# Last two dense batches in an order of their own, twelve result buffers, and one late batch's statistics on ScalarE

## The chip, the cores and the metric

The kernel runs on one core of a Trainium2 chip. The time is the device time of one execution in microseconds; the number compared is the median of several executions. Five engines work side by side, each through its own list in order: TensorE (PE, with its weight loads as PEld), VectorE (DVE), ScalarE (ACT), GpSimd (POOL) and SyncE (SP, which here only issues DMAs). They wait for each other by semaphores. "us" is a microsecond.

## What is computed

An input x of 8 batches x 512 tokens x 128 channels, all in fp32, goes through one layer. First a linear attention, then a mixture of experts, each with a residual and a layer norm:

```python
x = layernorm(x + attn(x))      # attn ends in "+ x" itself, so 2x + ...
x = layernorm(x + ffn(x))

# attn: xn = layernorm(x) * gamma + beta ; q, k, v = split(xn @ w_qkv), 4 heads of 32
#   k = softmax(k, over the 512 tokens); context = k^T v ; out = (q/sqrt(32)) @ context
#   return out @ w_out + b_out + x
# ffn, 4096 tokens, 8 experts, hidden 256:
probs = softmax(xf @ w_router.T)
topw, topi = top_k(probs, 2);  topw = topw / sum(topw)
shared = (silu(xf @ sg.T) * (xf @ su.T)) @ sd.T
routed = sum over the 2 chosen experts e of topw * ((silu(xf @ Wg[e].T) * (xf @ Wu[e].T)) @ Wd[e].T)
return routed + shared
```

## The kernel before

The work has three stages. Everything is scheduled by hand: each engine's block is straight code, and what runs when is set by the order in that block and the semaphore waits.

**Dense stage, a software pipeline over batches.** A period `i` (0 to 10) treats three batches at once: the attention of batch `i`, the residual, norm and router logits of batch `i-1`, and the top-2 choice, ranks and shared expert of batch `i-2`; the shared expert's last product (`shared_down`) is of batch `i-3`. From period 8 on there is no new attention, so the engines have less to cover each other with. Periods 8, 9 and 10 are called the changeover here; their names are these.

- `attend(7)`, `residual(7)`, `first_stats/aggr/var(7)` (DVE), the inverse root by a power on POOL (`norm2`), `first_bias(7)` (DVE), `first_norm(7)` (ACT), `turn_x1(7)` (PE transposes), `x1_high` (ACT) and `x1_low` (DVE), which split fp32 into two parts, and `route(7)` (PE, router logits).
- `best_two`, `choose`, `members`, `sum_members`, `count_before` (DVE) find the two experts of a token and count; `rank` (PE) turns the counts into places; `places_and_weights` (DVE) writes each row's destination and weight. The weight needs exp of the gap of the two logits, `gap_power`, on ACT. POOL's `scatter` then writes 8 x 128 rows per batch into the expert regions in memory (`xs_dram`) by indirect DMA.
- The shared expert: `shared_gate`, `shared_up` (PE, three matmuls of 512 columns each, per half h), `silu` (ACT), `product` (DVE, gives `hid_s`), `shared_down` (PE, 16 matmul passes), `base_sum` (DVE).
- `keep_clock(6, pA)` are six matmuls without use, in period 8 before `route(7)`. The trace shows each of them as two passes.
- Batches 0 to 4 are group 0, batches 5 to 7 group 1 (`FIRST` = 5). After each group the counts become a table of tiles (`count_tiles`, `read_table`, `pack_experts`), and `store_pads` (SP) fills the ends of the regions with zero rows, 8 DMAs.

**Routed stage.** 78 tiles of 128 rows (47 of group 0, 31 of group 1), each with one expert. SP loads tile j into `xin[j % 16]`; PE transposes pairs of tiles (`turn_rows`), DVE and ACT split them (`xt_high`, `xt_low`), PE does `routed_up` (three matmuls of 512 columns), ACT silu, DVE `routed_product`, PE `turn_hidden`, ACT `copy_hT`, PE `routed_down`, DVE `weighted` into a result buffer `ysb[j % 8]`, and POOL scatters the result to `ys_dram`. A tile's `xin` buffer is loaded again only when the scatter of its result has landed, since the row numbers lie in it. Between the tiles the end sums of batches 0 to 4 are spread: `half_sum`, `whole_sum`, `last_stats`, `last_aggr`, `last_var`, with batch 0 finished there and batches 1 to 4 (`LATE`) left without the inverse root and the last norm.

**End stage.** When all results have landed, SP loads the first results and ACT the second results of batches 5, 6, 7 (256 KB each). POOL takes the inverse roots of batches 1 to 4, ACT normalises them (16 x `last_norm`), DVE does the sums and statistics of batches 5, 6, 7 one after the other, and SP stores. The last batch's norm is halved between ACT and DVE.

Of the kernel before, what the change touches and what calls it, by code (L numbers as in the profile page):

```python
# [5 lines left out]
def build(nc, x_d, small_d, bout_d, experts_d, out_d):  # L6
    F32, F32R, BF16 = mybir.dt.float32, mybir.dt.float32r, mybir.dt.bfloat16
    U32, I32 = mybir.dt.uint32, mybir.dt.int32
    ALU = mybir.AluOpType
# [31 lines left out]
    XR, YR = 16, 8  # L41
# [3 lines left out]
    with ctx:  # L45
# [31 lines left out]
        neg_half = sb("neg_half", [P, C])  # L77
        iota_e = sb("iota_e", [P, E], U32)
# [70 lines left out]
        ysb = [sb(f"ysb{i}", [P, D]) for i in range(YR)]  # L149
# [9 lines left out]
        out_sb = x_all  # L159

# [56 lines left out]
        out_stored, half_ready = sem("out_stored"), sem("half_ready")  # L217

# [32 lines left out]
        def _(sp):  # L251
# [91 lines left out]
            for b in GROUPS[1]:  # L343
                load_results(b)
            for b in range(LATE[0], B - 1):
                store_out(b)
            H1, H2 = slice(0, C // 2), slice(C // 2, C)
            sp.wait_ge(half_ready, C // 2)
            sp.dma_start(out_view[B - 1][:, H2, :], out_sb[:, B - 1, H2, :]).then_inc(out_stored, 16)
            sp.wait_ge(out_ready, C * (B - 1) + C // 2)  # L350
            sp.dma_start(out_view[B - 1][:, H1, :], out_sb[:, B - 1, H1, :]).then_inc(out_stored, 16)
            sp.wait_ge(out_stored, 16 * (B + 1))
# [3 lines left out]
        def _(pool):  # L356
            pool.memset(ident[:, :], 0.0).then_inc(ident_zero, 1)
            pool.memset(neg_half[:, :], -0.5).then_inc(bases_made, 1)
            pool.memset(share[:, :], 2.0 / P).then_inc(bases_made, 1)
# [13 lines left out]

            def scatter(a, c):
# [10 lines left out]
            pool.wait_ge(bases_made, 1)  # L385
# [27 lines left out]
            for i in range(PERIODS):  # L413
# [29 lines left out]
            for b in range(LATE[0], B):  # L443
                norm3(b)


        @block.scalar
        def _(act):
# [49 lines left out]
            for i in range(PERIODS):  # L498
                if ok(i - 3):
                    if i - 3 < B - 1:  # L500
                        silu(i - 3, 1)
# [8 lines left out]
                if i - 2 == B - 1:  # L510
                    xt_high(0)
                    silu(i - 2, 0)
                    silu(i - 2, 1)
                if ok(i - 2):
# [7 lines left out]
                if ok(i - 2) and i - 2 < B - 1:  # L522
# [34 lines left out]
            for b in GROUPS[1]:  # L557
                act.dma_start(y_in[1][:, b, :, :], ys_view[1, b]).then_inc(batch_loaded[b], 16)
            for b in range(LATE[0], B):
                for c in range(C if b < B - 1 else C // 2):  # L560
                    last_norm(b, c)


        @block.vector
        def _(dve):
# [130 lines left out]
            def places_and_weights(a):  # L696
                g = slice(a * C, (a + 1) * C)
                dve.wait_ge(den_done, a + 1)
                dve.reciprocal(rows[0][:, g, WGT], den[:, :]).then_inc(w0_done, 1)
# [7 lines left out]
                if a == B - 1:  # L707
# [3 lines left out]
                                  rank[:, :, None, :].to_broadcast([P, C, K, E]), ALU.mult).then_inc(slot_of_done, 1)  # L711
                dve.wait_ge(w0_done, a + 1)
                dve.tensor_tensor(rows[1][:, g, WGT], gap_exp[a % 2][:, :], rows[0][:, g, WGT], ALU.mult).then_inc(wgt_done, 1)
                dve.wait_ge(slot_of_done, a + 1)
# [81 lines left out]
            dve.wait_ge(bases_made, 2)  # L796
# [11 lines left out]
            for i in range(PERIODS):  # L808
# [3 lines left out]
                if ok(i):  # L812
                    key_max(i)
# [11 lines left out]
                if ok(i):  # L825
                    key_inverse(i)
# [8 lines left out]
                if i - 2 == B - 1:  # L835
                    xt_low(0)
                    base_sum(i - 3)
                    for h in range(HH):
# [470 lines left out]
```

## Time and profile before

| what | value |
|---|---|
| median of 3 runs | 265.33 us (265.33, 265.49, 263.90) |
| the profiled execution | 265.33 us, of which 263.6 us are the span from its first to its last instruction |
| TensorE, matmuls | busy 223.9 us, 85% of the span |
| VectorE | 188.5 us, 72% |
| ScalarE | 155.3 us, 59% |
| GpSimd | 168.7 us, 64% |
| dense stage and changeover | from 0 to about 123 us |
| routed stage | about 123 to 237 us |
| end stage | about 237 us to the end |

How to read it: 1.7 us lie outside the span. TensorE is the busiest engine, but its share is a mean over three stages; what an edit is worth has to be read in its own stage, from what is waited for there. All times in the rows below count from the start of the span.

### The profile page before, as it was taken

How to read it: one execution, taken by the hardware profiler on the slowest of the kernel's cores; microseconds unless marked ns; L12 is line 12 of the kernel's file. 1: busy time of each engine (PE TensorE's matmuls, PEld its weight loads, DVE VectorE, ACT ScalarE, POOL GpSimd, SP SyncE). 2: the span in 40 equal slices, each digit the busy share in tenths (PEclk: the TensorE clock that was granted, in tenths of full speed). 3: DMA queues.
4: the chain of work that ended last, by engine and by line, in shares of the span. 5: the costliest groups of instructions: out<-in, count | busy, mean ns of one | idle time of the engine just before them, and what ended most of it. 6: DMA issues, size and time to landing. Idle time of an engine off the chain costs nothing.

```text
span 263.6 us, 6148 instructions
## 1 busy us (share of the span) xinstructions
PE 223.9 (85%) x1490; PEld 193.3 (73%) x1490; DVE 188.5 (72%) x788; ACT 155.3 (59%) x363; POOL 168.7 (64%) x212
## 2 busy tenths in 40 slices
PE   7677879999999999898999999999999999990000
PEld 7455757897888887776999898999999999970000
DVE  3967689898889987776656656565656999970670
ACT  2235258778796875755666666666666667640950
POOL 3542227877878787876777766666765777668240
PEclk9999799999999999799999999999999999997555
DMA  6996102213121223374424332333326785110942
GB/s 188 330 392 142 40 0 93 73 52 92 41 92 52 82 92 113 90 189 103 118 81 108 100 96 83 94 80 89 89 52 187 209 231 139 51 36 7 296 137 80
DMA packets 42657, 30.41 MB, mean 115 GB/s; under 512 B 4824, under 2 KB 39262, under 8 KB 42624
## 3 DMA queue, kind: packets, MB, share of 16 engines
q1 hardware_dynamic: 36496, 20.77, 29.4%
q0 software_dynamic: 4544, 8.47, 9.8%
q10 hardware_dynamic: 1584, 0.79, 1.2%
q8 instruction: 14, 0.23, 0.4%
q14 instruction: 19, 0.16, 0.2%
HBM read 15.35 MB, written 13.47 MB: 109 GB/s over the span
## 4 chain that ended last, share of the span: by engine, by line
PE 48%; DVE 3%; DMA 2%; POOL 1%; issue 1%; ACT 1%; POOLq 0%; ACTq 0%; DVEq 0%
PE bank L1250 13%; PE bank L1155 7%; PE bank L1156 7%; PE bank L1157 7%; PE bank L1239 6%; PE bank L1134 3%; DMA rows<-ys_dram 2%; PE bank L1119 1%; PE bank L1125 1%; DMA ys_dram<-ysb,xin 1%; POOL ys_dram L437 1%; DVE stats L909 1%; ACT rows L476 1%; PE bank L1096 1%; DVE base L904 1%
## 5 line engine op out<-in xcount | busy, mean ns | idle before, releaser
L437 POOL DMA_INDIRECT ys_dram<-ysb,xin x78 | 76.7, 983 | 33.6 <-issue 27.8
L382 POOL DMA_INDIRECT xs_dram<-rows,pos x64 | 63.1, 987 | 22.3 <-issue 18.2
L886 DVE TENSOR_TENSOR hid_r<-bank,silu_r 128x256 f32<-128x256 f32 x78 | 32.9, 422 | 34.3 <-ACT silu_r L531 32.2
L1250 PEld LDWEIGHTS bank<-w_raw,hT 128*128 128x128 f32 x312 | 46.6, 190 | 7.1 <-issue 0.3
L1250 PE MATMUL bank<-w_raw,hT 128*128 x312 | 47.4, 274 | 0.0
L366 POOL TENSOR_TENSOR rstd<-vareps,neg_half 128x4 f32<-128x4 f32 x24 | 25.3, 1058 | 31.0 <-DVE vareps L583 14.8
L531 ACT ACTIVATE silu_r<-bank 128x256 f32<-128x256 f32 x78 | 29.9, 383 | 20.1 <-PE bank L1157 20.1
L1155 PE MATMUL bank<-w_hi,xt_hi 128*128 x78 | 37.5, 481 | 0.8 <-DVE xt_lo L776 0.8
L461 ACT ACTIVATE hT<-bank 128x256 f32<-128x256 f32 x78 | 30.0, 384 | 13.8 <-PE bank L1239 13.8
L1156 PE MATMUL bank<-w_hi,xt_lo 128*128 x78 | 31.0, 398 | 0.0
L1157 PE MATMUL bank<-w_lo,xt_hi 128*128 x78 | 30.7, 394 | 0.0
L1239 PE MATMUL bank<-ident,hid_r 128*128 128x128 f32 x156 | 29.9, 273 | 0.0
L892 DVE TENSOR_SCALAR ysb<-bank,xin 128x128 f32<-128x128 f32 x78 | 26.7, 342 | 0.9 <-PE bank L1250 0.9
L494 ACT ACTIVATE xt_hi<-bank 128x256 fp32r<-128x256 f32 x39 | 14.9, 383 | 15.2 <-PE bank L1134 13.8
L1239 PEld LDWEIGHTS bank<-ident,hid_r 128*128 128x128 f32 x156 | 19.5, 141 | 0.2 <-DVE hid_r L886 0.2
L540 ACT ACTIVATE x_all<-base,nb,rstd 128x128 f32<-128x128 f32 x30 | 12.4, 480 | 11.0 <-DVE nb L924 11.0
L1119 PEld LDWEIGHTS bank<-w_raw,hid_s 128*128 128x128 f32 x128 | 15.5, 192 | 3.2 <-issue 2.4
L1157 PEld LDWEIGHTS bank<-w_lo,xt_hi 128*128 128x128 f32 x78 | 14.7, 188 | 3.6
L776 DVE TENSOR_TENSOR xt_lo<-bank,xt_hi 128x256 fp32r<-128x256 f32 x39 | 16.5, 424 | 0.8 <-ACT xt_hi L494 0.8
L1119 PE MATMUL bank<-w_raw,hid_s 128*128 128x128 f32 x128 | 15.7, 276 | 0.1
L1155 PEld LDWEIGHTS bank<-w_hi,xt_hi 128*128 128x128 f32 x78 | 14.8, 190 | 1.0 <-issue 1.0
L1156 PEld LDWEIGHTS bank<-w_hi,xt_lo 128*128 128x128 f32 x78 | 15.0, 192 | 0.0
(157 smaller groups left out, 464.1 us busy)
## 6 DMA issues: line engine op xcount, KB each, us to landing
xin<-xs_dram SPq DMA_DIRECT2D x78, 65.0 KB, 2.4
w_raw<-experts_in SPq DMA_DIRECT2D x9, 384.0 KB, 7.1
rows<-ys_dram SPq DMA_DIRECT2D x13, 256.0 KB, 5.1
x_all<-x_in SPq DMA_DIRECT2D x8, 256.0 KB, 6.0
rows<-rows SPq DMA_DIRECT2D x8, 256.0 KB, 2.8
out<-x_all SPq DMA_DIRECT2D x7, 256.0 KB
ys_dram<-ysb,xin POOLq DMA_INDIRECT x78, 2.3
xs_dram<-pad_rows SPq DMA_DIRECT2D x16, 65.0 KB
```

The lines of the kernel that those rows point to most:

```text
L382: pool.indirect_dma_start(xs_dram[group_of(a)][:, :], bass.IndirectOffsetOnAxis(pos[a % 2][:, c, k:k + 1], 0), rows[k][:, g, :], None).the ...
L437: pool.indirect_dma_start(ys_dram[:, :], bass.IndirectOffsetOnAxis(xin[j % XR][:, IDX:IDX + 1].bitcast(U32), 0), ysb[j % YR][:, :], None, ...
L461: act.activation(dst, src, ACT.Copy).then_inc(done, 1)
L531: act.activation(silu_r[j % 2][:, :], r_gu[j % 3][:, 0:H], ACT.Silu).then_inc(rsilu_done, 1)
L886: dve.tensor_tensor(hid_r[j % 2][:, :], r_gu[j % 3][:, H:GU], silu_r[j % 2][:, :], ALU.mult).then_inc(rhid_done, 1)
L892: dve.tensor_scalar(ysb[j % YR][:, :], r_y[j % 2][:, 0:D], xin[j % XR][:, WGT:WGT + 1], None, ALU.mult)\
L1119: last = pe.matmul(py[:, c * D:(c + 1) * D], hid_s[h][:, c * P:(c + 1) * P], w_raw[:, SH, WD + h * P:WD + (h + 1) * P], start=h == 0, stop ...
L1155: pe.matmul(dst, hi, whi, start=True, stop=False)
L1156: pe.matmul(dst, lo, whi, start=False, stop=False)
L1157: pe.matmul(dst, hi, wlo, start=False, stop=True).then_inc(up_done, 1)
L1239: last = pe.transpose(r_hT[j % 2][:, h * P:(h + 1) * P], hid_r[j % 2][:, h * P:(h + 1) * P], ident[:, :])
L1250: last = pe.matmul(r_y[j % 2][:, 0:D], hT[j % 3][:, h * P:(h + 1) * P], wd, start=h == 0, stop=h == HH - 1)
```

## The change

Six things are edited together.

1. **Changeover, batch 6.** In period 8, PE does `shared_up(6, 1)` ahead of `rank(6)` and does `shared_down(6)` where `keep_clock(6)` stood. For that ACT does the two `silu(6, .)` ahead of `first_norm(7)`, and DVE does `product(6, 1)` and `product(6, 0)` directly behind `count_before(6)`. DVE's two `weights_low` go behind `x1_low(7)`, `base_sum(5)` goes ahead of `best_two(6)`.
2. **Changeover, batch 7.** PE does `shared_up(7, 1)` ahead of `rank(7)`; the wait for `shared_down(6)` is no longer there in period 9. `base_sum(6)` goes behind the products of batch 7. `read_table(1)` and `pack_experts(1)` go behind the first `xt_low`.
3. **The exp of the gap** of batches 6 and 7 becomes a power of e on POOL, between its scatters, in place of an exp on ACT.
4. **`store_pads(0)`** is issued one period earlier.
5. **Result buffers** `ysb`: twelve in place of eight; the four new ones lie in `expT`, which the dense stage no longer uses by then.
6. **End stage.** Batch 5's loads are split in halves; the sums of its halves are done apart. Its mean and variance are taken by ACT (a pass with a running sum, then a pass of squares around the mean) while DVE has batch 6. DVE normalises batches 1 and 2 while it waits for the loads. The order of norms and stores is 1, 2, 3, 4, 6, 5, 7.

```diff
-    XR, YR = 16, 8
+    XR, YR = 16, 12
-        ysb = [sb(f"ysb{i}", [P, D]) for i in range(YR)]
+        ysb = [sb(f"ysb{i}", [P, D]) for i in range(YR - C)] + [expT[:, c * D:(c + 1) * D] for c in range(C)]
...
@@ sync
-                if a == GROUPS[0][-1] + 2:
+                if a == GROUPS[0][-1] + 1:
                     store_pads(0)
...
+            sp.dma_start(y_in[0][:, FIRST, H1, :], ys_view[0, FIRST][:, H1, :]).then_inc(batch_loaded[FIRST], 16)
+            sp.dma_start(y_in[0][:, FIRST, H2, :], ys_view[0, FIRST][:, H2, :]).then_inc(rest_loaded, 16)
...
@@ gpsimd
+            def gap_power(a):
+                pool.wait_ge(gap_done, a + 1)
+                pool.wait_ge(wgt_done, a - 1)
+                pool.tensor_tensor(gap_exp[a % 2][:, :], euler[:, :], gap[a % 2][:, :], ALU.pow).then_inc(gap_exp_done, 1)
...
+                if i - 2 == B - 2:
+                    gap_power(i - 2)
                 if ok(i - 3):
                     scatter(i - 3, C - 1)
                 if ok(i - 2):
                     for c in range(C - 1):
+                        if i - 2 == B - 2 and c == C - 2:
+                            gap_power(i - 1)
                         scatter(i - 2, c)
...
@@ scalar
+                if i - 2 == B - 2:
+                    silu(i - 2, 1)
+                    silu(i - 2, 0)
...
+            for c in range(C):
+                if c % 2 == 0:
+                    act.wait_ge(res3_done, FIRST + 1 + c // 2)
+                last = act.activation(out_sb[:, FIRST, c, :], base[:, FIRST * C + c, :], ACT.Identity,
+                                      accum_out=row_sum[:, c:c + 1])
+            last.then_inc(row_sums, 1)
+            act.wait_ge(neg_mean_done, 1)
+            for c in range(C):
+                last = act.activation(out_sb[:, FIRST, c, :], base[:, FIRST * C + c, :], ACT.Square,
+                                      bias=neg_mean[:, c:c + 1], accum_out=square_sum[:, c:c + 1])
+            last.then_inc(row_sums, 1)
...
@@ vector, the end stage
+            half_sum(F, columns=H1)
+            whole_sum(F, n=F + 1, columns=H1)
+            dve.wait_ge(rest_loaded, 16 * K)
+            half_sum(F, columns=H2)
+            whole_sum(F, n=F + 2, columns=H2)
+            half_sum(F + 1)
+            whole_sum(F + 1, n=F + 3)
+            last_stats(F + 1, n=F + 3)
+            dve.wait_ge(row_sums, 1)
...
@@ tensor
-                if ok(i - 3):
+                if ok(i - 3) and i - 3 != B - 2:
                     shared_down(i - 3)
...
+                    if i - 2 >= B - 2:
+                        shared_up(i - 2, 1)
                     rank(i - 2)
...
-                if i == B:
-                    keep_clock(6, pA)
+                if i - 2 == B - 2:
+                    shared_down(i - 2)
                 if ok(i - 1):
                     route(i - 1)
```

In the lists below a line of the source, an operation, its output and inputs stand in a row; `hid_s` is the shared expert's hidden, `table` and `digits` the tile table, `slot_of` and `pos` the places, `den` and the `rows<-` rows the weights, `x_lo` is `x1_low(7)`. On VectorE in period 8, from the end of `count_before(6)` on, before:

```order
L689 TENSOR_TENSOR before<-before,member_sum 128x8
L694 TENSOR_SCALAR den<-gap_exp 128x4
L734 TENSOR_TENSOR base<-bank,rows 128x512
L699 RECIPROCAL rows<-den 128x4
L762 TENSOR_TENSOR table<-bank,tile_off 2x48
L764 TENSOR_TENSOR digits<-bank,digit 1x48
L710 TENSOR_TENSOR slot_of<-chosen,bank 128x64
L713 TENSOR_TENSOR rows<-gap_exp,rows 128x4
L718 TENSOR_REDUCE pos<-slot_of 128x8
L769 TENSOR_REDUCE packed<-digits 1x6
L722 TENSOR_TENSOR w_lo<-w_raw,w_hi 128x512 x2
L641 TENSOR_TENSOR x_lo<-bank,x_hi 128x512
```

and after:

```order
L741 TENSOR_TENSOR before<-before,member_sum 128x8
L787 TENSOR_TENSOR hid_s<-bank,silu_s 128x512 x2
L820 TENSOR_TENSOR table<-bank,tile_off 2x48
L822 TENSOR_TENSOR digits<-bank,digit 1x48
L763 TENSOR_TENSOR slot_of<-chosen,bank 128x64
L746 TENSOR_SCALAR den<-gap_exp 128x4
L750 RECIPROCAL rows<-den 128x4
L776 TENSOR_REDUCE pos<-slot_of 128x8
L769 TENSOR_TENSOR rows<-gap_exp,rows 128x4
L693 TENSOR_TENSOR x_lo<-bank,x_hi 128x512
L827 TENSOR_REDUCE packed<-digits 1x6
L780 TENSOR_TENSOR w_lo<-w_raw,w_hi 128x512 x2
```

The two products of batch 6 (`hid_s`) have moved up to the front, and the two `w_lo` from ahead of `x_lo` to behind it, which puts them ahead of the logits. On TensorE in the same period, from the transposes `turn_x1(7)` (L1029, after it L1149) to the first of the router matmuls (`router`), before:

```order
L1092 MATMUL bank<-passed,steps_w 2x48
L1029 MATMUL bank<-ident,rows 128x128 x4
L1096 MATMUL bank<-x_hi,w_hi 128x512
L1097 MATMUL bank<-x_lo,w_hi 128x512
L1098 MATMUL bank<-x_hi,w_lo 128x512
L1125 MATMUL bank<-ident 128x128 x6
L1049 MATMUL bank<-router,x_hi 128x16
```

and after:

```order
L1212 MATMUL bank<-passed,steps_w 2x48
L1149 MATMUL bank<-ident,rows 128x128 x4
L1239 MATMUL bank<-w_raw,hid_s 128x128 x8
L1169 MATMUL bank<-router,x_hi 128x16
L1170 MATMUL bank<-router,x_lo 128x8
```

The useless matmuls and one `shared_up` have left this place, and `shared_down(6)` stands in it. On VectorE in the end stage, from the first sum of batch 5 to the variance of batch 6, before:

```order
L899 TENSOR_TENSOR base<-base,rows 128x512
L904 TENSOR_TENSOR base<-base,rows 128x512
L909 BN_STATS stats<-base 128x6 x4
L915 BN_AGGR mv<-stats 128x2 x4
L920 TENSOR_SCALAR vareps<-mv 128x4
L899 TENSOR_TENSOR base<-base,rows 128x512
L904 TENSOR_TENSOR base<-base,rows 128x512
L909 BN_STATS stats<-base 128x6 x4
L924 SCALAR_TENSOR_TENSOR nb<-mv,rstd 128x4
L915 BN_AGGR mv<-stats 128x2 x4
L920 TENSOR_SCALAR vareps<-mv 128x4
```

and after:

```order
L991 TENSOR_TENSOR base<-base,rows 128x256
L996 TENSOR_TENSOR base<-base,rows 128x256
L991 TENSOR_TENSOR base<-base,rows 128x256
L996 TENSOR_TENSOR base<-base,rows 128x256
L991 TENSOR_TENSOR base<-base,rows 128x512
L996 TENSOR_TENSOR base<-base,rows 128x512
L1001 BN_STATS stats<-base 128x6 x4
L1064 TENSOR_SCALAR neg_mean<-row_sum 128x4
L1007 BN_AGGR mv<-stats 128x2 x4
L1012 TENSOR_SCALAR vareps<-mv 128x4
```

Batch 5 has four half sums and no statistics on VectorE now; `neg_mean` waits for ScalarE's sums.

## Rows read from the trace of the kernel before

**Rows 1.** The page's first line.

```profile
span 263.6 us, 6148 instructions
```

**Rows 2.** Timeline of TensorE, changeover: start, duration, engine, line, operation, [idle before <-releaser].

```profile
106.10 0.19 PE L1060 MATMUL bank<-member,tri 128*128 128x32 bf16 x1 [1.24 <-DVE before L689]
...
108.54 2.67 PE L1125 MATMUL bank<-ident 128*128 128x128 f32 x12
...
118.22 2.05 PE L1119 MATMUL bank<-w_raw,hid_s 128*128 128x128 f32 x16
...
122.91 0.49 PE L1155 MATMUL bank<-w_hi,xt_hi 128*128 x1 [0.75 <-DVE xt_lo L776]
```

**Rows 3.** Chain that ended last: start, us, what; changeover and end of routing.

```profile
114.80 0.24 PE bank L1096
...
235.48 1.33 PE bank L1250 x8
```

**Rows 4.** Half-microsecond windows: busy PE, PEld, DVE, ACT, POOL, granted clock, DMA.

```profile
107.50:108.00 0.50, 0.50 (x3) 0.42 (x2) 0.50 (x1) 0.33 (x1) 0.30 (x1) 0.57 0.04 12
...
110.50:111.00 0.50, 0.50 (x5) 0.50 (x4) 0.50 (x2) 0.16 (x1) 0.28 (x1) 0.51 0.56 124
```

**Rows 5.** Timeline of VectorE, changeover.

```profile
103.26 0.36 DVE L657 MAX8 top<-logits 128x8 f32<-128x8 f32 x4
...
105.88 0.17 DVE L689 TENSOR_TENSOR before<-before,member_sum 128x8 bf16<-128x8 bf16 x1
...
107.41 1.27 DVE L722 TENSOR_TENSOR w_lo<-w_raw,w_hi 128x512 fp32r<-128x512 f32 x2
...
112.03 0.19 DVE L648 COPY logits_lo<-bank 128x32 f32<-128x32 f32 x1 [0.54 <-PE bank L1050]
...
114.30 0.17 DVE L689 TENSOR_TENSOR before<-before,member_sum 128x8 bf16<-128x8 bf16 x1
...
118.17 0.22 DVE L694 TENSOR_SCALAR den<-gap_exp 128x4 f32<-128x4 f32 x1
...
120.31 0.69 DVE L734 TENSOR_TENSOR base<-bank,rows 128x512 f32<-128x512 f32 x1 [0.68 <-PE bank L1119]
```

**Rows 6.** Timeline of GpSimd and of SyncE's queue, changeover.

```profile
104.26 1.04 POOL L366 TENSOR_TENSOR rstd<-vareps,neg_half 128x4 f32<-128x4 f32 x1
...
109.42 1.94 SPq L317 DMA_DIRECT2D xin<-xs_dram  x4
...
129.82 1.00 POOL L437 DMA_INDIRECT ys_dram<-ysb,xin  x1 [0.30 <-issue]
```

**Rows 7.** Chain that ended last, end stage.

```profile
242.14 0.04 ACTq L556
...
242.21 4.28 DMA rows<-ys_dram
...
249.37 0.70 DVE base L899
...
255.20 1.05 POOLq L45
256.28 0.17 DVE nb L924
```

**Rows 8.** ScalarE's three loads of second results (L558), 5, 6, 7: issue to landing.

```profile
DMA to landing us min/median/max: 4.3/5.6/6.9
```

**Rows 9.** Timeline of ScalarE: an exp with a running sum; four last norms.

```profile
92.27 0.69 ACT L471 ACTIVATE expT<-bank,kneg 128x512 f32<-128x512 f32 x1 [1.04 <-DVE kneg L593]
...
92.85 0.19 ACT L471 ACTIVATION_READ_ACCUMULATOR expT<-bank,kneg 128x1 f32 x1
...
251.79 1.65 ACT L540 ACTIVATE x_all<-base,nb,rstd 128x128 f32<-128x128 f32 x4 [1.72 <-DVE nb L924]
```

**Rows 10.** Timeline of GpSimd, end stage: inverse roots beside an idle and a busy VectorE.

```profile
240.83 3.99 POOL L366 TENSOR_TENSOR rstd<-vareps,neg_half 128x4 f32<-128x4 f32 x4
...
252.39 1.39 POOL L366 TENSOR_TENSOR rstd<-vareps,neg_half 128x4 f32<-128x4 f32 x1 [1.46 <-DVE vareps L920]
```

More of the change, by code:

```diff
@@ L442, in _ @@
                     norm3(b)
-            for b in range(LATE[0], B):
+            for b in LATE:
                 norm3(b)
+            for n, b in enumerate((FIRST + 1, FIRST, FIRST + 2)):
+                inverse_root(rstd3[:, b, :], vareps3[:, b, :], ve3_done, FIRST + 1 + n, rstd3_done)
         @block.scalar
@@ L806, in make_tri @@
                 dve.tensor_tensor(tri_e[:, :], tri_e[:, :], ident[0:E, 0:E], ALU.add).then_inc(tri_cast, 1)
-            for i in range(PERIODS):
+            for i in range(B):
                 if ok(i - 1):
@@ L834, in _ @@
                     count_before(i - 2)
[L835 to L838, printed above, removed]
-                        product(i - 2, h)
-                if ok(i - 2):
                     denominators(i - 2)
-                if ok(i - 3) and i - 2 != B - 1:
+                if ok(i - 3):
                     base_sum(i - 3)
                 if ok(i - 2):
-                    places_and_weights(i - 2)
+                    first_weights(i - 2)
+                    spread_ranks(i - 2)
+                    second_weights(i - 2)
+                    places(i - 2)
                 if i - 2 == GROUPS[0][-1]:
@@ L880, in _ @@
                     sum_logits(i - 1)
+            a = B - 2
+            residual(B - 1)
+            first_stats(B - 1)
+            first_aggr(B - 1)
+            first_var(B - 1)
+            base_sum(B - 3)
+            best_two(a)
+            choose(a)
+            first_bias(B - 1)
+            members(a)
+            sum_members(a)
+            count_before(a)
+            product(a, 1)
+            product(a, 0)
+            spread_ranks(a)
+            denominators(a)
+            first_weights(a)
+            places(a)
+            second_weights(a)
+            x1_low(B - 1)
+            pack_experts(0)
+            weights_low(E - 2)
+            weights_low(E - 1)
+            low_logits(B - 1)
+            sum_logits(B - 1)
+            a = B - 1
+            best_two(a)
+            choose(a)
+            members(a)
+            sum_members(a)
+            count_before(a)
+            xt_low(0)
+            product(a, 0)
+            product(a, 1)
+            base_sum(B - 2)
+            denominators(a)
+            first_weights(a)
+            spread_ranks(a)
+            second_weights(a)
+            places(a)
+            count_tiles(1)
+            base_sum(B - 1)
             def routed_product(j):
@@ L931, in _ @@
                     routed_product(j)
-                if j == 0:
-                    read_table(1)
-                    pack_experts(1)
                 if j >= 3:
@@ L938, in _ @@
                     xt_low(j // 2 + 1)
+                if j == 0:
+                    read_table(1)
+                    pack_experts(1)
                 b, step = last_step(j, 0)
```

154 lines of the change are left out of this document (91 added, 63 removed).

## The prediction, made before the changed kernel ran

> **What bounds the kernel now.** First the page's span: the profiled execution took 265.33 us, which is also the median, and 263.6 of it are span [rows 1]; so a microsecond won in the span is taken off 265.33. Next the chain of waits that ended last, to see which engine holds the end in which stage. From the changeover on it is nearly all TensorE: the routed stage starts its steady run with tile 2 at 122.91 [rows 2] and ends at 236.8, the end of the last products [rows 3]. That is 113.9 us for 76 tiles, 1.5 us each, with no wait of TensorE worth the name inside. Nothing in the change touches a routed tile's work, so the change can win at two places alone: how early tile 2 starts, and how long the end stage takes after 236.8. Both are read off the timelines.
>
> **The changeover as it is.** The reader is to see in [rows 2, 4, 5] that TensorE is held three times. It sits idle 1.24 us before `rank(6)` at 106.10, since `count_before(6)` on VectorE ends only at 106.05. Then its clock: the granted clock falls from 1.00 to 0.50, that is from 2.4 to 1.2 GHz, inside the window 107.50 to 108.00 and rises inside 110.50 to 111.00, after that idle time and a thin stretch of small matmuls and transposes. At this clock the twelve passes of `keep_clock` last until 108.54 + 2.67 = 111.21, though `x1_low(7)`, for which `route(7)` waits, is done about 0.7 us after 108.6. Last, after `route(7)` the chain runs through both engines: logits on VectorE at 112.03, `count_before(7)` from 114.30, products, `shared_down(7)` at 118.22, base sum at 120.31, tile 2 at 122.91 [rows 2, 5].
>
> **Period 8 after the change, step by step.** All durations are those of the rows. `base_sum(5)` (0.69 us) now stands ahead of `best_two(6)`, which moves from 103.26 to 104.2 [rows 5]; but VectorE waited afterwards for the root, which POOL gives at 104.26 + 1.04 = 105.30 [rows 6], so `count_before(6)` ends only 0.3 us later, at 106.35. TensorE has one `shared_up` more ahead of that point, three matmuls at 0.24 us [rows 3], so it idles about 0.95 us and not 1.24. The two silus come to ScalarE while it is idle and the products follow at once on VectorE, so `hid_s` is ready at 106.4 + 2 x 0.7 = 107.8; `turn_x1(7)` ends about then too. `shared_down(6)` takes 1.75 us at full clock: to 109.6. VectorE does the places and weights (about 0.95 us) and `x1_low(7)` by 109.5. `route(7)` thus starts at 109.6 in place of 111.2, with `shared_down(6)` already behind it.
>
> **Period 9 and on.** The `weights_low` pair (1.27 us [rows 5]) now comes between `x1_low(7)` and the logits: they end at 111.0, and the logits are ready on TensorE at 110.8, so the copy of the logits starts at 111.0, not 112.03. From there `count_before(7)` takes 114.30 + 0.17 - 112.03 = 2.44 us: 113.45. TensorE meanwhile has `shared_gate(7, .)`, the first `turn_rows` and both `shared_up`, 12 matmuls at 0.24 plus 0.2, and reaches `rank(7)` at 113.5: it neither waits nor is waited for. `xt_low(0)` 0.4, two products 1.35: `shared_down(7)` starts at 115.3 in place of 118.22, 2.9 us earlier. Then VectorE has `base_sum(6)` 0.7 and the weights, places and tile counts of batch 7, which took from 118.17 to 119.63, 1.46 us: done 117.4. `shared_down(7)` ends at 117.1 to 117.3, `base_sum(7)` follows at 117.45 where it stood at 120.31, and from it to tile 2 there were 2.6 us; `pack_experts(1)` (0.19) is now behind `xt_low`. Tile 2 starts at 120.2: **2.7 us saved with the clock full**.
>
> **The same with the clock fall.** TensorE's thin stretch is hardly shorter than before (its large matmuls now pause from 105.4 to 107.8, before from 104.9 to 107.3), so the fall may come again. Then the 16 passes of `shared_down(6)` run at about twice the time, as the twelve of `keep_clock` did (0.21 each [rows 2]), to 111.2; `route(7)` starts as late as before, logits at 112.3, `count_before(7)` 114.8, and with the extra `shared_up(7, 1)` TensorE is the later one: rank ends at 115.6, the products at 116.65, tile 2 at 121.45. **1.45 us saved.** That a single execution can do without the fall I take from the three times of the kernel before: 263.90 stands 1.5 under the other two, and without the fall `route(7)` would have come 1.5 to 1.7 us earlier there.
>
> **Edits that cost or give nothing.** The exps leave ScalarE with four table loads, but ScalarE was waiting around all of them. On POOL the two powers cost 1.04 each [rows 6]; the first is done at 106.7, the second at about 115.9, before VectorE asks (107.9 and 116.0). Queued behind them are the scatters: the first result scatter moves from 129.82 [rows 6] to about 131.3. Tile 16's load waits for its landing (2.3 us), and two loads with 2.4 us landing follow: tiles 16 and 17 are there at 137.4, and TensorE, 2.7 us earlier than before, wants them at 138.7. Slack 1.3 us, growing by 0.2 a tile. `store_pads(0)` goes to a time at which SP only waited, and tile 0's loads, issued at 109.42 [rows 6] after the pads had landed, are now bound by `read_table(0)` at 108.1 plus 0.8: 108.9, landed at 111.8, for a use at 111.2; the 0.6 us are covered by VectorE's chain. The twelve buffers free nothing that anyone waited for: the ninth result is written at 134.9, the first has landed at 133.6.
>
> **The end stage.** Against: after the last landing each queue goes through the semaphores of the remaining buffers, about 0.08 us each (three steps to 242.21 [rows 7]); the last tile has buffer 5 in both kernels, with 6 behind it and not 2: +0.3 us. Stores of batches 1 and 2 now start a microsecond earlier, into the loads. For: the first halves of batch 5 land at about 245.8 (a whole one 4.3 us after issue [rows 8]), so batch 5's sums, four of 0.42 us, end at 247.6. Then it waits: batch 6 landed at 242.7 + 5.6 = 248.3 before [rows 8], and with 0.3 us more of semaphores, half a microsecond of one more issue or of early stores, I put it at 249.0, where its sums began at 249.37 before [rows 7]. From there VectorE needs: sums 1.45, statistics 0.87, `neg_mean` 0.1, `last_aggr` and `last_var` 0.55, sums 1.45, a wait for ScalarE's squares 0.2, two small ones 0.2, statistics 0.87, the last two 0.55: 255.3, against 255.2 before. The wait: four norms take 1.65 us [rows 9]; with a read of the accumulator, 0.19, I take 2.2 for a pass; the squares start at 251.3 and end at 253.6. What follows (root, bias, two norms, stores from 256.28 on) is unchanged but for two small stores more in SP's queue. **Together +0.2 us**, bounds -0.9 (batch 6 lands as before and nothing waits) and +0.9.
>
> Here a rule speaks against the change. POOL's roots for batches 1 to 4 took 1.0 each (3.99 in all) beside an idle VectorE, but 1.39 beside a busy one [rows 10]; now VectorE normalises beside them. The Trainium skill, "GPSIMD Engine Reference", section "Key points", says that the two share interfaces to SBUF, with contention when VectorE's instruction has two SBUF inputs or is in a 2-port mode. By it three roots could cost 1.2 us more, and the first sum start at 246.1, 0.3 later; by the rows it is nothing, since the two-input sums stand beside the 1.39 and these norms have one input.
>
> **Rivals.** (a) The clock falls again: 265.33 - 1.45 + 0.2 = 264.1. For: the pause is as long. Against: less idle before `rank(6)`, and one run in three had the time of no fall. (b) The end stage gains as well: batch 6 lands by 248.4, 0.8 less: 262.0 (263.3 with the fall). Against: the transfers share one bandwidth. (c) Tile 16 comes late: scatters beside VectorE's two-input operations can be longer, four of them by 0.45 would use up the slack and cost 0.7: 263.5. (d) On the other side, slower: ScalarE's statistics end last. Its instruction with a sum is known only at 512 columns, 0.69 + 0.19 = 0.88 [rows 9]; if it takes that at 128 too, a pass is 3.5 us, the sums end at 251.6 and the squares at 255.3 where VectorE wants them at 253.5, and the end comes 1.9 later in all: 264.7, or with the clock fall 265.9. It decides from about 0.75 us per instruction with the fall.
>
> **How the numbers follow.** Forecast: 265.33 - 2.7 + 0.2 = **262.8** us, chance 0.44; (a) 0.32; (b) 0.09; (c) 0.07; (d) 0.08. A measurement of this kernel tells about 1% from no change, 2.65 us: under 262.7 lies a little less than half of the forecast's case, (b), and some of (a): 0.34; slower than 268 is none of the cases worked out, 0.04 for what I don't see; within, 0.62. The range leaves out the far ends of (b) and (d): 261.7 to 265.2; the forecast's own is 262.0 to 263.6.
>
> **What would show it.** Tile 2's first matmul at 120.2 (right), 121.5 (a), over 122 (wrong in the changeover). `shared_down(6)` running from 107.8 to 109.6. The 76 tiles in 113.9 us; more means (c). First half sum at 245.8, batch 6's sums at 249.0, no longer wait before `neg_mean` or the variance of batch 5 than 0.3. The prediction would be wrong if the tile loads or the packed experts hold TensorE in period 9, or if a pass of ScalarE is far from 2.2 us.

## The result, and the profile after

The changed kernel takes 263.45 us (median of 20 executions, 261.50 to 266.05), the kernel before 265.04 us beside it (20 executions, 262.83 to 267.45): ratio 0.9946, 95% interval 0.9923 to 0.9969. That is 1.4 us faster by the ratio and 1.6 us by the medians, less than the 1% that the prediction named as the least it could tell from no change. Forecast were 262.8 us, 2.5 us less than before, and a range of 261.7 to 265.2.

The profiled execution took 261.78 us, 3.55 less than the one of before; this overstates the change. The page's first line and the row of the granted clock in 40 slices:

```profile
span 260.0 us, 6138 instructions
PEclk9999999999999999999999999999999999996555
```

and the same row before:

```profile
PEclk9999799999999999799999999999999999997555
```

This execution has no clock fall before the end stage. In the one of before the clock fell twice, in the changeover and also around 30 us, in batches that the change does not touch: `attend(7)` started at 99.84 there and starts at 98.67 here, and these 1.17 us are no merit of the change. So the stages are measured by their lengths: the **changeover** from the first matmul of `attend(7)` to tile 2, the **routed stage** from there to the end of the last products, the **end stage** from there to the last bias on VectorE.

| us | changeover | routed | end stage | last bias to end of span | span |
|---|---|---|---|---|---|
| before | 23.07 | 113.88 | 19.49 | 7.3 | 263.6 |
| after | 20.00 | 113.87 | 20.19 | 7.3 | 260.0 |

**The changeover.** Timeline of TensorE, rows that answer to [rows 2]:

```profile
98.67 1.14 PE L1142 MATMUL bank<-mix,xnT 128*128 128x128 f32 x8
...
104.99 0.19 PE L1180 MATMUL bank<-member,tri 128*128 128x32 bf16 x1 [0.63 <-DVE before L741]
...
106.29 1.98 PE L1239 MATMUL bank<-w_raw,hid_s 128*128 128x128 f32 x16
...
108.02 0.26 PE L1169 MATMUL bank<-router,x_hi 128*128 128x16 f32 x1
...
113.81 2.02 PE L1239 MATMUL bank<-w_raw,hid_s 128*128 128x128 f32 x16 [0.43 <-DVE base L792]
...
118.67 0.50 PE L1275 MATMUL bank<-w_hi,xt_hi 128*128 x1 [0.41 <-DVE digits L822]
```

`shared_down(6)` (106.29) takes 1.98 us, the time of the full clock, and `route(7)` follows at 108.02, 9.35 us after `attend(7)`. A window that answers to [rows 4] (busy PE, PEld, DVE, ACT, POOL, granted clock, DMA):

```profile
107.50:108.00 0.50, 0.50 (x7) 0.50 (x7) 0.50 (x3) 0.00 (x0) 0.37 (x1) 1.00 0.00 0
```

On VectorE, after [rows 5], the copy of the logits, the last product, and then a wait of VectorE (1.24 us) that was not there before:

```profile
109.10 0.19 DVE L700 COPY logits_lo<-bank 128x32 f32<-128x32 f32 x1
...
111.78 1.28 DVE L787 TENSOR_TENSOR hid_s<-bank,silu_s 128x512 f32<-128x512 f32 x2
112.98 0.68 DVE L792 TENSOR_TENSOR base<-bank,rows 128x512 f32<-128x512 f32 x1
114.89 0.17 DVE L746 TENSOR_SCALAR den<-gap_exp 128x4 f32<-128x4 f32 x1 [1.24 <-POOL gap_exp L395]
```

and on GpSimd its cause, the power of batch 7 in the middle of the scatters of batch 6:

```profile
112.84 0.96 POOL L405 DMA_INDIRECT xs_dram<-rows,pos  x1 [0.30 <-issue]
113.82 1.04 POOL L395 TENSOR_TENSOR gap_exp<-euler,gap 128x4 f32<-128x4 f32 x1
```

The places of batch 7 stand behind `den` in VectorE's order, so the wait reaches tile 2 in part.

**The end stage.** The chain that ended last, after [rows 7]. Before, it went through the first of ScalarE's three loads (4.28 us) and the sums of all three batches; now it enters at the load of batch 6, the first DMA of `L592`:

```profile
235.60 2.10 DMA ys_dram<-ysb,xin
238.52 0.49 ACTq L590
239.03 6.51 DMA rows<-ys_dram
245.57 0.70 DVE base L991
...
251.65 1.05 POOLq L45
```

VectorE's timeline shows the sums of batch 5 in halves, right behind the work before them, and then an idle time of 2.87 us:

```profile
240.94 0.42 DVE L991 TENSOR_TENSOR base<-base,rows 128x256 f32<-128x256 f32 x1
...
245.57 0.69 DVE L991 TENSOR_TENSOR base<-base,rows 128x512 f32<-128x512 f32 x1 [2.87 <-DMA rows<-ys_dram]
...
252.73 0.16 DVE L1016 SCALAR_TENSOR_TENSOR nb<-mv,rstd 128x4 f32<-128x4 f32 x1 [0.42 <-POOL rstd L383]
```

Batch 6 is on ScalarE's queue 6.5 us, where the second of three loads took 5.6 [rows 8]:

```profile
DMA to landing us min/median/max: 6.5/7.0/7.6
```

On SyncE's queue, which carries the first results of the same batches, it is the other way round. The three loads before, and batches 6 and 7 after:

```profile
DMA to landing us min/median/max: 3.8/5.1/6.3
...
DMA to landing us min/median/max: 4.9/5.8/6.6
```

Batch 6 took 5.1 us there before and 4.9 now. The sum needs both, and ScalarE's comes last.

ScalarE's own statistics are quick. One instruction of the first pass and one of the second, each with its read of the accumulator:

```profile
243.22 0.29 ACT L600 ACTIVATE x_all<-base 128x128 f32<-128x128 f32 x1
243.42 0.19 ACT L600 ACTIVATION_READ_ACCUMULATOR x_all<-base 128x1 f32 x1
...
248.00 0.40 ACT L605 ACTIVATE x_all<-base,neg_mean 128x128 f32<-128x128 f32 x1 [3.51 <-DVE neg_mean L1064]
248.30 0.19 ACT L605 ACTIVATION_READ_ACCUMULATOR x_all<-base,neg_mean 128x1 f32 x1
```

The four of the second pass end at 249.65: 1.65 us.

### The profile page after: what moved, and what is told of

Its sections match the earlier page's. It is cut to its first block, busy times and chain, and to the rows that moved or that the text cites. A ratio compares the mean times of both kernels' runs of the same rounds, so it can differ in the third digit from the quotient of the medians.

```text
span 260.0 us, 6138 instructions
## 1 busy us (share of the span) xinstructions
PE 219.9 (85%) x1478; PEld 189.6 (73%) x1478; DVE 190.2 (73%) x793; ACT 148.7 (57%) x363; POOL 170.8 (66%) x215
## 4 chain that ended last, share of the span: by engine, by line
PE 44%; DMA 3%; DVE 3%; POOL 2%; issue 1%; ACTq 1%; POOLq 0%; ACT 0%
PE bank L1372 13%; PE bank L1275 7%; PE bank L1276 7%; PE bank L1277 7%; PE bank L1361 6%; PE bank L1254 3%; DMA rows<-ys_dram 3%; POOL rstd L383 1%; DMA ys_dram<-ysb,xin 1%; POOL ys_dram L464 1%; POOLq L45 0%; POOL gap_exp L395 0%; DVE stats L1001 0%; DVE base L991 0%; DVE base L996 0%
## 5 line engine op out<-in xcount | busy, mean ns | idle before, releaser
L464 POOL DMA_INDIRECT ys_dram<-ysb,xin x54 | 53.0, 982 | 19.7 <-issue 14.1
L464 POOL DMA_INDIRECT ys_dram<-expT,xin x24 | 23.6, 984 | 9.1 <-issue 7.7
L983 DVE TENSOR_SCALAR ysb<-bank,xin 128x128 f32<-128x128 f32 x54 | 18.5, 343 | 0.9 <-PE bank L1372 0.9
L1254 PE MATMUL bank<-ident,xin 128*128 128x128 f32 x78 | 15.0, 274 | 0.0
```

The costliest lines, as they stand in the source:

```text
L464: pool.indirect_dma_start(ys_dram[:, :], bass.IndirectOffsetOnAxis(xin[j % XR][:, IDX:IDX + 1].bitcast(U32), 0), ysb[j % YR][:, :], None, ...
```

## The experiments

Four sessions, of four, four, three and one comparison; in each the kernel before ran beside the experiments (medians 265.4, 264.97, 265.71 and 264.88 us). Ratios are to it; where an interval is given it is the 95% one. None of them leaves out or changes any of the computation. The times of one kernel scatter by 2 to 4 us, and the mean granted clock scatters with them: the profiles show the clock fallen for 3.4 us from about 18 us on, from about 30 us on, at both or at neither, in batches that the change does not touch. So stage lengths of the profiles tell more than single times. But each is one execution of its kernel, and not always a typical one.

**The changeover alone.** The changed kernel with the end stage and the eight buffers of before:

```diff
-    XR, YR = 16, 12
+    XR, YR = 16, 8
-            sp.dma_start(y_in[0][:, FIRST, H1, :], ...)   # halves, early norms, ScalarE's statistics
+            for b in GROUPS[1]:
+                load_results(b)                           # and all of the end stage as before
```

> The change's order for batches 6 and 7 alone, with the end stage of the kernel before and eight result buffers. My theory: all of the gain is here. From attend(7)'s first matmul to tile 2's first matmul 20.0 us, as in the whole change (23.1 before), or 21.3 where the clock falls; from the last routed product to the last nb 19.5 us as before, in place of 20.2. So the median is 0.7 us under the whole change's, about 2.1 us (0.8%) under before. Rival 1: the twelve buffers matter; then tiles wait for results in the routed stage (tile 2 to last product over 114.4 us in place of 113.9) or DVE waits before a weighted result. Rival 2: the end stage's edits gain in the median although the one profile says loss; then this kernel is slower than the whole change.

Measured: 261.76 us, 0.9859 (0.9820 to 0.9898); changeover 20.00, routed 114.37, end stage 19.42. This alone is more than the whole change. The extra 0.5 us of the routed stage are one wait on VectorE for a result buffer, which lets one tile start 0.7 us late:

```profile
136.79 0.35 DVE L952 TENSOR_SCALAR ysb<-bank,xin 128x128 f32<-128x128 f32 x1 [0.81 <-DMA ys_dram<-ysb,xin]
```

**The end stage alone.** The kernel before with the end stage of the changed one (the other side of the same edit):

> The kernel before with the change's end stage alone (halved loads of batch 5, its statistics by ScalarE, batches 1 and 2 normalised by VectorE, the order 1, 2, 3, 4, 6, 5, 7), eight buffers. My theory: last product to last nb 19.9 us (20.2 less the four semaphores at 0.08 that twelve buffers add), 0.4 more than before, with VectorE waiting over 2.5 us for batch 6's loads; time ratio 1.000 to 1.003. Rival (the edits pay): 18.7 us or less, ratio 0.997.

Measured: 266.19 us, 1.0022 (0.9993 to 1.0051); changeover 23.02, end stage 21.33 in place of 19.49. Batch 6's load took 7.7 us and VectorE waited 4.1 us for it. In stage lengths the new end stage costs, and more than was forecast. In the median it is not clear of noise: 0.8 us more than before, with an interval that takes in no change, and the profiled execution was the slowest of its twelve (267.66 us).

**The stores later.**

```diff
+            sp.wait_ge(batch_loaded[FIRST + 1], 16 + 16 * K)
             for i, b in enumerate(LATE):                  # stores of batches 1 to 4
```

> The whole change, but SP issues the stores of batches 1 to 4 only when batch 6's loads have landed. Theory A (early stores share the bandwidth with batch 6's loads): batch 6 lands at least 1 us earlier, 5.0 to 5.5 us after its issue on ACT's queue in place of 6.5, VectorE's wait for it falls from 2.9 to under 1.9 us, last product to last nb 19.2 us. Rival B (the halved loads and one more issue per queue delay it): the landing stays over 6.2 us after issue and the stage at 20.2. Either way the stores pile up later and could hold the end: then the end of the span comes later after the last nb than the 7.3 us of the whole change.

Measured: 262.35 us, 0.9883 (0.9844 to 0.9923); batch 6 landed after 5.4 us, end stage 19.04. This looked like proof that the early stores delay the load; the eighth run below took that back.

**The power of batch 7 one scatter earlier.**

```diff
-                        if i - 2 == B - 2 and c == C - 2:
+                        if i - 2 == B - 2 and c == C - 3:
                             gap_power(i - 1)
```

> The whole change, but POOL takes batch 7's power (the exp of the gap) one column of scatters earlier, after two in place of four of batch 6's scatters. In the profile after, VectorE waits 1.24 us for it before the weights of batch 7. Theory: the wait goes, the tile counts come 1.2 us earlier, shared_down(7)'s end is late next, and the changeover (attend(7) to tile 2) shrinks by 0.4 to 0.6 us, to 19.5. Rival: base_sum(7) and shared_down(7) already set it, no change (20.0).

Measured: 263.36 us, 0.9912 (0.9876 to 0.9948); changeover 19.50. VectorE's `den` now follows its predecessor without a wait. Half a microsecond of the 1.24 us had reached tile 2.

**Twelve buffers without the new end stage**, e1 with the twelve buffers back:

> The changeover of the changed kernel with the end stage of before, as in e1, but with twelve result buffers in place of eight. In e1's trace one result of the routed stage waited 0.81 us for the scatter of the result eight tiles before it, and tile 2 to the last product took 114.37 us, where every kernel with twelve buffers took 113.9 to 114.0. Theory A (the ring of eight costs once the changeover is shorter): no such wait, routed stage 113.9, end stage 19.4 plus 0.3 for four more semaphores; net 0.2 less than e1 of the same clock. Theory B (the 0.5 us have another source, such as a late tile): 114.3 again, and the semaphores make it 0.3 slower than e1.

Measured: 262.59 us, 0.9908 (0.9873 to 0.9944); routed 114.45, end stage 19.60. The wait for a buffer is gone, and in this execution nothing is won, since right behind it stands tile 16's load:

```profile
138.75 0.41 PE L1196 MATMUL bank<-ident,xin 128*128 128x128 f32 x2 [0.23 <-DMA xin<-xs_dram]
```

The tiles from there on started 0.58 us late for it. Both theories were half right: the ring did hold VectorE, but removing it can expose the next limit at nearly the same place. It does not always: four of the eleven profiles with twelve buffers and the new order (the changed kernel's, e8, e10, e11) have no such delay and no other, and 113.7 to 113.9 us of routed stage, half a microsecond less than e1. In the medians e5 stands 0.8 us over e1, with intervals that overlap.

**The same with the early power.** Last two edits together:

> e5 with the last batch's power on GpSimd one scatter earlier. Theory: attend(7) to tile 2 takes 19.5 us in place of 20.0, as in e4; all else like e5, so about 261.2 us, and the lowest median of all so far if the end stage of the whole change is what costs. Rival: the power delayed a scatter and with it the first results, then the routed stage is longer by 0.3.

Measured: 262.35 us, 0.9929 (0.9902 to 0.9955); changeover 19.53, routed 113.85, end stage 19.67. The stage lengths are as expected, the median is 1.1 us above.

**TensorE's pause filled.**

```diff
+                    if i - 2 == B - 2:
+                        keep_clock(5, pA)
                     rank(i - 2)
```

> e6 with five more 128-column matmuls on scratch in TensorE's pause ahead of rank(6), the one idle time of 0.6 us in the changeover. Theory A (the pause and the thin stretch behind it bring the clock fall in about half of the executions, and that is why the median of the whole change lies between the two times forecast): the mean clock of the executions rises by 0.003 to 0.005 and the median falls by 0.5 to 1 us against e6. Theory B (the falls that vary from execution to execution lie elsewhere): clocks and median as e6 within 0.3 us.

Measured: 262.38 us, 0.9897 (0.9869 to 0.9925), changeover 19.48, the clock averaged over the executions 0.950 against 0.948 without the fill, the median that of e6: theory B. There was nothing left to cure. (The routed stage of this profile is the longest of all, 114.60 us; 0.8 us of it arise around tiles 59 and 60, next to a wait of VectorE of 1.10 us for a load of results of the first batches.) In all twelve profiles that have the new order, the granted clock is 1.00 from 100 to 120 us. With the old order it falls: before at 107.5 to 111 [rows 4], and in the end stage alone:

```profile
108.00:110.00 2.00, 2.00 (x10) 1.85 (x9) 1.68 (x3) 1.91 (x3) 1.61 (x2) 0.61 0.14 36
110.00:112.00 2.00, 2.00 (x13) 2.00 (x11) 1.29 (x2) 1.06 (x2) 1.47 (x2) 0.53 0.72 169
```

**Late stores and early power on the whole change:**

> The whole change with both repairs: stores of batches 1 to 4 behind the landing of batch 6's loads (e3), and the power one scatter earlier (e4). The gains should add: changeover 19.5, end stage 19.05, about 261.9 us. Against e6 it tells what the rest of the new end stage (batch 5's statistics on ScalarE, batches in halves) is worth with the stores out of the way: 0.3 to 0.4 us less than e6 in lengths of stages if it gains, equal or more if it does not.

Measured: 262.34 us, 0.9891 (0.9870 to 0.9913); changeover 19.49, but end stage 20.43. The stores are as late as in e3, and batch 6's load took 6.8 us all the same. So late stores do not by themselves bring the load forward; early ones do not hold it back where batch 5 is loaded whole, as the next run shows. That they add something to it is not ruled out: the medians of the two kernels with late stores and split loads (262.35 and 262.34 us) stand 1.1 us under the whole change's, and this profile (264.14 us) is the slowest of its seven executions.

**Batch 5 loaded whole**, both queues:

```diff
-            act.dma_start(y_in[1][:, FIRST, H1, :], ...).then_inc(batch_loaded[FIRST], 16)
-            act.dma_start(y_in[1][:, FIRST, H2, :], ...).then_inc(rest_loaded, 16)
-            for b in range(FIRST + 1, B):
+            for b in range(FIRST, B):
                 act.dma_start(y_in[1][:, b, :, :], ys_view[1, b]).then_inc(batch_loaded[b], 16)
```

> The whole change with one thing undone: batch 5's rows are loaded whole, one DMA per queue in place of two; sums in halves, ScalarE's statistics and early stores stay. In six traces so far the new end stage ended 7.15 us after batch 6's loads had landed, and the old one 9.77 us after batch 5's had. Theory A (the two extra DMAs put batch 6 later in the queues and cut its transfers): batch 6's sums start at most 6.1 us after the first load's issue on ScalarE's queue, where the whole change had 7.5, and the last bias stands 13.3 to 13.5 us after that issue (14.66 in the whole change, 14.07 before). Theory B (the early stores, or chance, set the landing): 7 us or more, and an end near 14.5.

Measured: 261.49 us, 0.9851 (0.9786 to 0.9917); batch 6 landed after 5.7 us, end stage 18.89, the last bias 13.34 us after the first load's issue on ScalarE's queue (239.18 to 252.52). Theory A. Its chain that ended last, to be set beside the changed kernel's:

```profile
239.63 5.71 DMA rows<-ys_dram
245.36 0.70 DVE base L987
```

Windows of a microsecond show why; last two columns: share of the DMA engines (it can pass 1) and GB/s. In the changed kernel, 3 to 6 us after the first load was issued:

```profile
241.00:242.00 1.00, 0.00 (x0) 0.00 (x0) 0.96 (x3) 1.00 (x4) 0.00 (x0) 0.50 0.87 203
242.00:243.00 1.00, 0.00 (x0) 0.00 (x0) 0.66 (x2) 1.00 (x4) 0.00 (x0) 0.50 0.77 192
243.00:244.00 1.00, 0.00 (x0) 0.00 (x0) 0.00 (x0) 1.00 (x6) 0.00 (x0) 0.50 0.45 113
```

and with whole loads, in the same microseconds after that issue:

```profile
242.00:243.00 1.00, 0.00 (x0) 0.00 (x0) 0.00 (x0) 1.00 (x4) 0.00 (x0) 0.50 1.16 337
243.00:244.00 1.00, 0.00 (x0) 0.00 (x0) 0.43 (x1) 1.00 (x4) 0.00 (x0) 0.50 1.21 297
244.00:245.00 1.00, 0.00 (x0) 0.00 (x0) 0.93 (x3) 0.87 (x5) 0.00 (x0) 0.50 1.21 284
```

The halves land early (2.5 to 3.3 us after issue), but then the DMA engines are not kept full. In e3, the exception whose batch 6 landed after 5.4 us, the same three microseconds have 244, 269 and 337 GB/s, so the landing follows what is moved there; why less is moved behind halves no run shows.

**All repairs.** Whole loads and whole sums, late stores, early power:

> All repairs at once: batch 5 loaded and summed whole, the stores of batches 1 to 4 behind the landing of batch 6's loads, and the last batch's power one scatter earlier. Theory A: batch 6's sums at 6.1 us after the first load's issue, the last bias at 13.25 us after it, changeover 19.5 us, about 261.3 us with the clocks of the other runs, the fastest so far by 0.8. Theory B: the end stage stays above 14 us from that issue, and the time is that of e6 and e8, 262.3.

Measured: 261.07 us, 0.9823 (0.9753 to 0.9892), the lowest median of all and 4.6 us under the kernel before beside it; but the intervals of e1, e9 and this run overlap, so which of the three is fastest is not shown. Changeover 19.50, routed 113.67, end stage 18.99, last bias 13.45 us after the issue.

**Batch 5's statistics on VectorE again**, in the wait for batch 6:

```diff
+            last_stats(F, n=F + 2)
+            last_aggr(F)
+            last_var(F)
             half_sum(F + 1)                               # ScalarE's two passes and neg_mean are gone
```

> The whole change with batch 5's statistics back on VectorE, where it waits for batch 6's loads (1.15 us of work in a wait of 2.9), and the last three batches in their natural order; loads and sums in halves and early norms stay. Theory A (with the end set by batch 6's landing, ScalarE's statistics gain nothing): the last bias comes 6.9 us after batch 6's sums start, as in the kernel before, in place of 7.16, so the time is equal to the whole change or 0.25 us less. Rival: VectorE's free 1.15 us count somewhere, then it is 0.5 us or more slower than the whole change.

Measured: 263.26 us, 0.9915 (0.9873 to 0.9957); from batch 6's first sum to the last bias 6.91 us in place of 7.16. Behind a load in halves, ScalarE's statistics gain nothing: VectorE has them done in its wait. Behind a whole load that wait is 0.1 to 0.3 us (e9, e10), and no run tests them there.

**The whole change once more:**

> The whole change once more, unchanged, in the session of the experiments. Its first comparison gave a ratio of 0.9946 [0.9923, 0.9969], but the changeover alone gave 0.9859 and the end stage alone 1.0022, and the product of the two is 0.988. Theory A (the parts add, and the first comparison was on the high side): 0.987 to 0.991. Theory B (the parts don't add: with an earlier changeover the new end stage costs more than alone): 0.993 to 0.996. Lengths of stages in either case: changeover 20.0, end stage 19.4 to 21.3 depending on when batch 6 lands, last bias 7.16 after its sums start.

Measured: 263.74 us, 0.9948 (0.9917 to 0.9979): the first comparison holds, and by the medians the parts do not add (e1 and e2 multiply to 0.988, under both intervals of the whole change, but the product has noise of its own). This profile took 263.87 us and had the same clock fall around 30 us as the one of before, so the two can be set side by side: `attend(7)` 0.16 later, changeover 19.99 (3.08 less), routed 114.27 (0.39 more), end stage 20.56 (1.07 more), together 1.46 us less, 265.33 to 263.87. The 0.39 are tile 16, which comes 0.6 us late in this execution of the unchanged program, less 0.2 that later tiles take back:

```profile
138.93 0.41 PE L1254 MATMUL bank<-ident,xin 128*128 128x128 f32 x2 [0.29 <-DMA xin<-xs_dram]
```

and the chain shows batch 6's load again:

```profile
240.77 6.87 DMA rows<-ys_dram
```

## Why the prediction was right, and where it was not

**The changeover** was right. The sum gave 20.36 us from `attend(7)` to tile 2 and 2.7 saved; measured are 20.00 and 3.07, in all seven profiles with that order and that place of the power 19.98 to 20.00. Each stop stands where the steps put it, a little earlier: `route(7)` 9.35 us after `attend(7)` (9.76 expected), the copy of the logits 10.43 (11.16). The term that failed here is in "Edits that cost or give nothing": batch 7's power was to be ready before VectorE asks. Its end was forecast well (16.06 us after `attend(7)`; 16.19 measured), but VectorE was there 1.2 us earlier than the sum had it; the wait cost 0.5 us (e4).

**Rival (a), the clock falls again**, did not come. It was given 0.32 because the pause between TensorE's large matmuls looked as long as before, 2.4 us. By the timelines it is 1.9 us (to 106.29) against 2.5, of which TensorE is idle 0.63 us against 1.24 [rows 2], where the sum had 0.95. No profile of the new order shows the fall. That the shorter pause is the reason is not shown: no run gives the new order a longer one. So the 3.07 us compare a changeover with the fall and one without, and the prediction's own two cases put the clock at 1.25 us of it. An estimate from single executions makes the clock's part smaller. The profiles without a fall have a mean clock of 0.953 and 0.957, those with one fall 0.945 to 0.951, those with two 0.937 to 0.945. The five executions of the kernel before at 0.956 or 0.957 took 263.27 to 263.56 us, the three of e1 at 0.955 took 260.71 to 261.07, which is 2.4 us less with no fall on either side, if executions of different sessions may be compared; the two profiles, of which only the one of before has the fall in the changeover, differ by 2.67. Nor does any run take the edits of the changeover (1 to 4) apart.

**The routed stage** was to be unchanged, with a slack of 1.3 us for tile 16 and, as rival (c), its being late (0.07). The slack is about nothing: tile 16 is late by 0.6 us in e5 and in the repeat, by 0.3 in e4 and e9, by 0.2 in e6, and not at all in the first profile. So (c) came in part, in five of the eleven profiles with twelve buffers, and not by longer scatters, as it was argued (they take 0.98 us on GpSimd as before). The step that failed is the landing of the first result scatter, put at 2.3 us. It took 3.7 us in the first profile and 4.3 in the repeat:

```profile
DMA to landing us min/median/max: 3.7/3.7/3.7
...
DMA to landing us min/median/max: 4.3/4.3/4.3
```

Tile 16's load is issued 0.15 us behind that landing, 15.5 and 16.1 us after tile 2 started, where the sum had 13.4. In e1, e4, e6, e9, e10 and e11 the scatter landed in 2.3 us, but there tile 17's load waits for the next scatter and is issued 16.4 to 17.0 us after tile 2, no earlier than in the others (16.0 to 16.6). TensorE wants the two tiles at 18.5. The statement that the twelve buffers free nothing was wrong too: with eight and the earlier tile 2 one result waits 0.81 us (e1). No gain by them shows in the medians of e1 and e5; in e5's profile tile 16 follows.

**The end stage** is the term that was mis-sized: +0.2 us forecast with a bound of +0.9, +0.70 measured in the first profile, +1.07 in the repeat, +1.84 alone (e2). The steps inside VectorE's chain hold. The semaphores cost 0.1 us, not 0.3 (first load issued 5.47 us after the last product of the changed kernel, 5.39 before). ScalarE's second pass took 1.65 us where 2.2 were allowed, and rival (d) would have needed 3.5. From batch 6's first sum to the last variance the sum had 6.3 us (249.0 to 255.3); measured are 6.04 (245.57 to 251.61), and from that first sum to the last bias it is 7.15 or 7.16 in every profile of this end stage. What failed is the landing of batch 6: 249.0, which is 12.2 us after the last product, was taken from the second of three whole loads, 5.6 us from issue, and the step costed the halves as one more issue. Measured are 13.0 us: the load is issued 0.6 us later than before, where the sum allowed 0.7, and is then under way 0.9 us longer, for which the sum had nothing. In all profiles, on ScalarE's queue:

| batch 5 loaded | issue to landing of batch 6, us |
|---|---|
| whole (before, e1, e5, e6, e7, e9, e10) | 5.6, 5.6, 5.6, 5.7, 5.6, 5.7, 5.8 |
| in halves (after, e2, e3, e4, e8, e11, e12) | 6.5, 7.7, 5.4, 6.1, 6.8, 6.8, 6.9 |

Of the second row only e3 lies under the first. On SyncE's queue batch 6 took 5.0 to 5.2 us in the profiles of the first row and 4.3 to 5.0 in those of the second, so it is not late there; e9, which differs from the changed kernel in the loads alone, is the run that ties ScalarE's late landing to the halves. With the chain measured this way the account is short: the new end is the first sum of batch 6, which starts as its load lands, plus 7.16 us, the old one the first sum of batch 5 plus 9.76 (before, e1, e5, e6, e7). The old end came 14.0 to 14.1 us after the first issue; batch 6 is issued 0.96 us after it when loaded behind halves, so the new one gains only if it lands within 5.9 us. Among the split loads only e3's did.

**POOL's roots beside VectorE.** The four roots took 4.12 us against 3.99 [rows 10] before, beside norms with one input each:

```profile
236.57 4.12 POOL L383 TENSOR_TENSOR rstd<-vareps,neg_half 128x4 f32<-128x4 f32 x4
```

The 0.13 us lay in front of loads that had not landed, so the choice to cost it at nothing held. The root beside the two-input sums took 1.39 in both kernels. With this, what the Trainium skill, "GPSIMD Engine Reference", section "Key points", says of instructions with two SBUF inputs agrees.

**The median.** 262.8 rested on 2.7 saved and 0.2 lost. The repeat's account is 3.08 saved, 0.39 and 1.07 lost: a gain larger than forecast, of which a half went to the last tile load and the last batches' loads. The forecast of the changeover was good; that the sum came out only 0.65 us under the measured median is in part luck, since its errors had opposite signs. What stays open: why a load behind halves takes 5.4 us in one execution and 7.7 in another; whether the early stores add to it (five profiles with them 6.1 to 7.7, two without 5.4 and 6.8); why the first scatter lands after 2.3 us in one profile and 4.3 in another; and why the medians of e5 and e6 stand above that of e1 although their stages are as short: their intervals overlap.

## What to carry to other kernels

When work behind a wait for several transfers is reordered, find out which transfer the new order waits for and cost its landing, not the first one's: splitting the first load brought its first half 1.4 us forward (2.9 us from issue against 4.3) and the load that then decided 0.9 us back (6.5 against 5.6). A shortened stage uses up the slack of every neighbour at once; here a helper's power, a ring of buffers and a tile load had all been hidden by the same 3 us. Compare profiles by stage lengths between two fixed instructions, since a clock fall elsewhere moves everything behind it.

## What the runs showed of the hardware

- On ScalarE's queue a load of 256 KB behind two loads of 128 KB landed later after its issue than behind one of 256 KB (6.1 to 7.7 us against 5.6 to 5.8, one exception at 5.4); on SyncE's queue, at the same time, it did not (4.3 to 5.0 against 5.0 to 5.2). In the changed kernel the DMA engines moved 113 to 203 GB/s in a stretch in which whole loads (e9) have 284 to 337.
- ScalarE's instruction with a sum over 128 columns took 0.29 us, the squares with a bias 0.39 or 0.40, and the accumulator read of 0.19 overlaps the next one: four in 1.27 or 1.65 us.
- One program in two executions (the changed kernel's two profiles): batch 6's load took 6.5 and 6.9 us, batch 7's 7.6 and 8.3, the first result scatter landed after 3.7 and 4.3, and the tiles behind tile 16's load started 0.6 us apart.
